# One activation table set named at the start, and logarithm and exponential of a half back to back, in a quantised vision-transformer layer

## The chip, the cores and the metric

The kernel runs on one core of one Trainium2 chip. The metric is the device time of one launch in microseconds. Three runs of the kernel before gave 240.67, 240.72 and 240.89 us, median 240.72 us.

## What is computed

64 images of 64x64x3 are cut into 16x16 patches, embedded into 192 channels and given a class token: 64 sequences of 17 tokens. One attention layer with 12 heads of 16 channels and one mixture-of-experts layer (8 experts, the likeliest one for each token) follow. The attention is quantised to 8 bits, and its softmax is a piecewise integer one:

```
x_int = x / scale;  x_int = x_int - max(x_int)
q = floor(x_int / x0_int);  r = x_int - x0_int * q
z = r * (r + b_int) + c_int
exp_int = floor(z * exp2(30 - q))
exp_sum = sum(exp_int)
sm  = round(exp_sum / exp_int)
big = floor(log2(sm)), rounded up from 1.5 on
attn = exp2(-big), or 0 where big >= 16
o = attn @ v
```

The part that matters here is `exp_sum / exp_int`: the kernel needs one over each of 119 x 2040 values.

## The kernel before, in words

Everything is written by hand as five instruction streams, one for each engine, with semaphores between them. There is no scheduler: the order in the source is the order on the engine. The stages are the embedding, layer norm and the product to queries, keys and values; the attention; the projection; routing; and 12 steps of expert products, of two units of 64 tokens each.

In the attention, 119 partitions hold the scores of 7 images, in 120 blocks of 17 scores. VectorE and ScalarE work on them in two halves of 60 blocks (1020 elements a partition). For each half ScalarE computes q (L1491) and the power (L1495), VectorE forms the exponential E (L1095, L1100, L1103; `e_ready` counts the finished halves). ScalarE then takes the logarithm of E into Y0 (L1505) and the exponential of minus that in place (L1508), which is 1/E; `y0_ready` counts halves. VectorE sums E over rows (L1107) and goes on in three parts: 60, 36 and 24 blocks (L1114 to L1120, `p_ready`); the first needs the first half of Y0 alone, the others the second.

Beside this the values v have to be turned. TensorE transposes them in 14 groups of 10 or 4 images (L660), into three banks of PSUM in rotation, and ScalarE copies each group out (L1469, `v_out(n)`, `v_exp_ready`). A group may be transposed once the copy three groups earlier is done. Between the logarithms of the two halves stand the copies `v_out(3)` and `v_out(4)`, behind the exponentials `v_out(5)` to `v_out(13)`. On TensorE 36 matmuls whose results nobody reads (`warm(36, 0)`, L494) stand ahead of group 8. After group 13 come 12 such matmuls, then a wait for all 14 copies and for the first `p_ready`, then the transposes of the probabilities (L670), 12 more idle matmuls, and the products of probabilities and values (L677, 128 of them).

ScalarE's functions come from tables that hold a set of functions. In the kernel before no set is named: the compiler puts a load (ACT_TABLE_LOAD) in front of each function that the loaded set lacks. There are four: ahead of the first copy (L1344), of the logarithm (L1505), of the exponential (L1508) and of Gelu (L1545). The short exponential of the routing (L1544) uses the set loaded at L1508.

Of the kernel before, what the change touches and what calls it, by code (L numbers as in the profile page):

```python
# [8 lines left out]
ACT = mybir.ActivationFunctionType  # L9
# [17 lines left out]
def tally(sem):  # L27


    count = [0]  # L30

    def mark(instruction):
        instruction.then_inc(sem, 1)
        count[0] += 1
        return count[0]

    return mark, lambda: count[0]


def vit_tower(nc, x, cls_tok, tok_w, tok_b, w_qkv, b_qkv, w_proj, b_proj, ws, bs, w1, b1, w2, b2, out):  # L40
    B, IMG, _, CH = x.shape
    PATCH = 16
    SIDE = IMG // PATCH
# [15 lines left out]
    R = GI * N  # L59
# [13 lines left out]
    with ExitStack() as ctx:  # L73
# [3 lines left out]
        def sem(name):  # L77
            return ctx.enter_context(nc.semaphore(name))
# [155 lines left out]
        def bank_b(b):  # L234
# [6 lines left out]
        vec, act_s, pool_s = sem("vec"), sem("act_s"), sem("pool_s")  # L241
# [15 lines left out]
        attn_scaled, xi_ready, q_ready, e_ready, y0_ready, power_ready, p_ready, pt_psum, pt_ready_v, pt_ready_a, av_psum = (sem(n) for n in (  # L257
            "attn_scaled", "xi_ready", "q_ready", "e_ready", "y0_ready", "power_ready", "p_ready", "pt_psum", "pt_ready_v", "pt_ready_a", "av_psum"))
# [70 lines left out]
        def experts_of(engine, t):  # L329
            _, values = nc.values_load_multi_w_load_instructions(unit_expert[0:1, 2 * t:2 * t + 2], engines=[engine],  # L330
                                                                 min_val=0, max_val=E - 1)
            return [bass.ds(e, 1) for e in values]
# [493 lines left out]
        def _(v):  # L826
# [249 lines left out]
            LH = L // 2  # L1076
            V_, E_, Y0, W_ = soft
            VI, _, QQ, WI = soft_i

            def half(ap, i):  # L1080
# [250 lines left out]
        def _(act):  # L1331
            mark, _ = tally(act_s)
# [9 lines left out]
            def pack(j):  # L1342
                act.wait_ge(x_in[j // SIDE], 16)
                act.copy(x_c[:, j, :].rearrange("p (r s) -> p r s", s=SEG),  # L1344
                         x_sb[:, j // SIDE, :, j % SIDE, :]).then_inc(packed_a, 1)

            def patches_out(j):
                act.wait_ge(xt_psum, j + 1)
                if j >= 2:
                    act.wait_ge(embed_psum, j - 1)  # L1350
                act.copy(x_t[j % 2].rearrange("p k t -> p (k t)"),
                         ps[:, 2 * (j % 2):2 * (j % 2) + 2, :].rearrange("p b c -> p (b c)")[:, 0:KC * 128]).then_inc(xt_ready, 1)
# [21 lines left out]
            def round_weights(chunks):  # L1374
                for c in chunks:
                    act.activation(w_v[h96, c], w_row[h96, c], ACT.Identity, bias=magic_c[h96],
                                   scale=w_inv[h96, c:c + 1]).then_inc(w_rounded, 1)

            pack(1)
            patches_out(0)  # L1380
            pack(3)
# [61 lines left out]
            for n, (c, a, b) in enumerate(((0, 0, part), (2, 0, part), (0, part, T), (2, part, T), (3, 0, T), (1, 0, T),  # L1443
                                           (4, 0, T), (5, 0, T))):
                if n in (1, 2, 3):
                    h0_out(n + 1)
                act.activation(y_sb[h96, c, a:b], y_sb[h96, c, a:b], ACT.Identity, bias=magic_c[h96],
                               scale=q_y[1][h96]).then_inc(y_rounded, 1)
# [16 lines left out]
            def v_out(n):  # L1465
                g, b0 = n // 7, (n % 7) * VB
                m = min(VB, B - b0)
                act.wait_ge(v_psum, n + 1)
                act.copy(v_exp[0:M, g, b0:b0 + m, :],  # L1469
                         bank_b(5 + n % 3)[0:M, 0:m * HALF].rearrange("p (b c) -> p b c", c=HALF)).then_inc(v_exp_ready, 1)  # L1470

            LH = L // 2
            V_, E_, Y0, _ = soft
# [7 lines left out]
                           scale=q_a[1][0:R]).then_inc(attn_scaled, 1)  # L1481
            act.activation(v3[:, 0:2], sv[:, 0:2], ACT.Identity, bias=magic_c[0:R], scale=q_a[1][0:R])
            act.activation(v3[:, 2], sv[:, 2], ACT.Identity, bias=magic_c[0:R],
                           scale=q_a[1][0:R]).then_inc(attn_scaled, 1)
            act.activation(v3[:, 3:5], sv[:, 3:5], ACT.Identity, bias=magic_c[0:R],
                           scale=q_a[1][0:R]).then_inc(attn_scaled, 1)
# [11 lines left out]
                    v_out(2)  # L1498

            for i in range(2):  # L1500
                if i == 1:
                    v_out(3)
                    v_out(4)
                act.wait_ge(e_ready, i + 1)
                n = mark(act.activation(Y0[0:R, i * LH:(i + 1) * LH], E_[0:R, i * LH:(i + 1) * LH], ACT.Ln))  # L1505
            act.wait_ge(act_s, n)
            for i in range(2):
                act.activation(Y0[0:R, i * LH:(i + 1) * LH], Y0[0:R, i * LH:(i + 1) * LH], ACT.Exp,  # L1508
                               scale=-1.0).then_inc(y0_ready, 1)
            for n in range(5, 14):  # L1510
                v_out(n)
            def turned(out, in_, scale):
# [10 lines left out]
            for t in range(2):  # L1523
                for g in range(2):
                    i = 4 * t + 2 * g
                    act.activation(o_v[h96, g, t * T // 2:(t + 1) * T // 2].rearrange("p (s t) -> p s t", s=2),
                                   ps[h96, i:i + 2, 0:AVI * N], ACT.Identity, bias=magic_c[h96],
                                   scale=q_o[1][h96]).then_inc(o_rounded, 1)
# [10 lines left out]
            for a, b, _ in PROJ[0::2]:  # L1539
                act.activation(proj_t[h96, :, a:b], proj_t[h96, :, a:b], ACT.Identity, bias=magic_c[h96],  # L1540
                               scale=q_p[1][h96]).then_inc(proj_rounded, 1)
# [90 lines left out]
```

## Time and profile before

| | |
|---|---|
| median of three runs | 240.72 us |
| the profiled execution, whole | 242.04 us |
| its span, first to last instruction | 240.3 us |
| around the span | 1.74 us |
| TensorE busy | 183.7 us (76%) |
| VectorE busy | 170.8 us (71%) |
| ScalarE busy | 141.6 us (59%) |
| GpSimd busy | 37.4 us (16%) |
| mean granted clock of TensorE | 0.813 |

Times in rows are microseconds from the start of the span. A row of the timeline gives start, duration (of a merged row: from the first start to the last end), engine, line, operation, what it writes and reads, and how many; in brackets the idle time before it and what ended it. Neighbours on one engine overlap by about 0.1 us. In the chain of waits a row is start, length, engine and tile. PEclk is the granted clock of TensorE: 1.00 is 2.4 GHz and 0.50 is 1.2 GHz. PEld is TensorE's load of weights.

### The profile page before, as it was taken

What the parts mean: (1) busy time and instruction counts of PE and PEld (TensorE: products, weight loads), DVE (VectorE), ACT (ScalarE), POOL (GpSimd) and SP (SyncE); (2) the same over time, 40 slices, a digit from 0 to 9 for tenths busy, and PEclk for the clock granted to TensorE, in tenths of its full rate; (3) what the DMA queues carried; (4) which work ended last, traced back from release to release, by engine and by line L of the source; (5) the groups of instructions that cost most, each with busy time, mean ns of one, the idle gap of its engine ahead of it and who ended that gap; (6) DMA issues with size and microseconds to landing.
All of it is one profiled execution on the core that took longest, in us unless ns stands there. A gap on an engine that the chain in (4) does not pass through costs nothing.

```text
span 240.3 us, 4434 instructions
## 1 busy us (share of the span) xinstructions
PE 183.7 (76%) x1567; PEld 140.7 (59%) x1567; DVE 170.8 (71%) x435; ACT 141.6 (59%) x199; POOL 37.4 (16%) x61
## 2 busy tenths in 40 slices
PE   2699999999599944297990612398779999999970
PEld 2588887545499944186990312384446656556650
DVE  3555466799799889979837989882637777666741
ACT  2526770699598999998202830224666766777610
POOL 8500103100000000000000001267111111112211
PEclk9999999799955555568555665599999999999996
DMA  6969950000299200000002990012510000000000
GB/s 246 313 225 319 314 100 6 1 0 3 51 337 327 74 1 0 0 3 3 0 3 75 338 425 16 1 45 77 146 52 19 19 16 15 3 16 20 18 25 0
DMA packets 15864, 21.95 MB, mean 91 GB/s; under 512 B 1152, under 2 KB 15042, under 8 KB 15458
## 3 DMA queue, kind: packets, MB, share of 16 engines
q1 hardware_dynamic: 13616, 19.31, 25.4%
q0 software_dynamic: 992, 1.69, 2.2%
q10 hardware_dynamic: 1234, 0.65, 1.0%
q8 instruction: 13, 0.21, 0.4%
q14 instruction: 9, 0.07, 0.1%
HBM read 18.76 MB, written 3.24 MB: 92 GB/s over the span
## 4 chain that ended last, share of the span: by engine, by line
PE 52%; DVE 23%; ACT 13%; DMA 4%; issue 3%; POOL 1%; ACTq 1%; DVEq 0%; POOLq 0%
PE ps L799 9%; PE ps L536 7%; PE ps L777 6%; PE ps L642 5%; DVE small L942 5%; DVE small L943 5%; DMA area_d<-in_L_tok_W_dram 4%; PE ps L787 4%; ACT area_d L1469 4%; PE ps L772 4%; PE ps L677 3%; PE ps L524 2%; PE ps L628 2%; PE ps L537 2%; PE ps L591 1%
## 5 line engine op out<-in xcount | busy, mean ns | idle before, releaser
L1278 DVE TENSOR_TENSOR area_a<-ps,area_d 64x384 f32<-64x384 f32 x48 | 26.7, 555 | 10.3 <-PE ps L779 9.2
L799 PE MATMUL ps<-w_sb,area_a 128*64 x144 | 25.5, 327 | 2.0 <-issue 1.1
L801 PE MATMUL ps<-area_c,area_a 128*64 128x192 f32 x144 | 25.5, 327 | 0.0
L799 PEld LDWEIGHTS ps<-w_sb,area_a 128*64 128x64 f32 x144 | 19.6, 137 | 8.3 <-issue 6.1
L660 PE MATMUL ps<-identb,area_a 96*102 96x96 bf16 x128 | 11.1, 257 | 12.7 <-ACT area_d L1469 10.4
L478 POOL DMA_INDIRECT out_dram<-area_a x12 | 11.7, 973 | 56.0 <-DVE area_a L1293 56.0
L1560 ACT ACTIVATE area_a<-ps 128x768 f32<-128x768 f32 x12 | 9.7, 811 | 18.0 <-PE ps L787 18.0
L591 PE MATMUL ps<-w_sb,w_t 96*96 96x512 bf16 (+1 forms) x108 | 19.4, 333 | 0.6 <-DVE w_sb L892 0.6
L801 PEld LDWEIGHTS ps<-area_c,area_a 128*64 128x64 f32 x144 | 19.6, 137 | 0.0
L536 PE MATMUL ps<-area_d,area_a 128*128 128x192 f32 x96 | 17.2, 329 | 1.5 <-DMA area_d<-in_L_tok_W_dram 1.5
L779 PE MATMUL ps<-area_a 128*64 128x384 f32 x48 | 18.1, 499 | 0.0
L777 PE MATMUL ps<-w_sb,area_a 128*64 x48 | 18.0, 499 | 0.0
L660 PEld LDWEIGHTS ps<-identb,area_a 96*102 96x102 bf16 x128 | 9.7, 170 | 14.1 <-ACT area_d L1469 11.2
L1369 ACT ACTIVATE area_a<-ps,small 96x512 f32<-96x512 f32 x12 | 14.9, 1280 | 4.5 <-PE ps L591 4.4
L1571 ACT COPY area_a<-w_rest 128x384 f32 x24 | 11.1, 509 | 9.7 <-issue 9.7
L536 PEld LDWEIGHTS ps<-area_d,area_a 128*128 128x128 f32 x96 | 15.4, 190 | 1.7 <-issue 1.7
L494 PE MATMUL ps<-ones_b 128*128 128x128 bf16 x124 | 12.6, 292 | 4.3 <-POOL smalli L428 4.3
L591 PEld LDWEIGHTS ps<-w_sb,w_t 96*96 96x96 bf16 x108 | 10.9, 129 | 8.5 <-issue 2.0
L453 POOL PARTITION_ALL_REDUCE small<-small x3 | 1.2, 417 | 85.2 <-DVE small L971 85.2
L494 PEld LDWEIGHTS ps<-ones_b 128*128 128x128 bf16 x124 | 11.9, 139 | 4.3 <-POOL smalli L428 4.3
L1578 ACT COPY area_c<-w_sb 128x1152 f32 x12 | 13.8, 1148 | 0.0
L942 DVE TENSOR_REDUCE small<-area_a 96x1 f32<-96x544 f32 (+2 forms) x17 | 11.5, 674 | 3.2 <-ACT area_a L1369 2.7
(244 smaller groups left out, 443.6 us busy)
## 6 DMA issues: line engine op xcount, KB each, us to landing
w_sb<-in_L_ffn_W_dram SPq DMA_DIRECT2D x6, 768.0 KB, 9.2
area_a<-in_x_dram SPq DMA_DIRECT2D x2, 1536.0 KB, 9.9
w_sb<-in_L_ffn_W_dram SPq DMA_DIRECT2D x2, 1536.0 KB, 12.6
area_d<-in_L_ffn_b_dram SPq DMA_DIRECT2D x1, 3072.0 KB, 14.6
w_rest<-in_L_ffn_W_dram SPq DMA_DIRECT2D x2, 768.0 KB, 16.0
slots<-area_c SPq DMA_DIRECT2D x1, 1176.0 KB, 6.8
area_a<-slots SPq DMA_DIRECT2D x1, 784.0 KB, 4.6
area_c<-in_L_ffn_b_dram SPq DMA_DIRECT2D x1, 768.0 KB, 8.1
```

Of the source, the lines that this page charges most:

```text
L494: pe.matmul(ps[:, bank, 0:128], ones_b[:, :], ones_b[:, :], start=True, stop=True)
L536: pe.matmul(ps[:, 4 + j % 2, 0:C], x_t[j % 2][:, k, :], tokw_sb[:, k, :], start=k == 0, stop=False)
L591: mm = pe.matmul(ps[0:HALF, bank, col:col + b - a], w_t[:, k, c * HALF:(c + 1) * HALF], x_part[0:HALF, q, k, a:b], start=n == 0, stop=n == 5)
L660: mm = pe.transpose(bank_b(5 + n % 3)[0:M, (b - b0) * HALF:(b - b0 + 1) * HALF], v_exp_t[0:HALF, g, b, :, :], identb[0:HALF, 0:HALF])
L777: pe.matmul(ps[unit(0), 2 * k + a, 0:FH], xg_t[k][:, a, unit(0)], w1_sb[:, even, half], start=False, stop=True)
L779: pe.matmul(ps[unit(1), 2 * k + a, 0:FH], xg_t[k][:, a, unit(1)], w1_odd[k][:, half], start=False, stop=True).then_inc(g1_psum, 1)
L799: pe.matmul(ps[unit(0), Y_BANK, 0:C], h_t[k][:, f, unit(0)], w2_sb[:, even, f, :], start=f == 0, stop=f == FC - 1)
L801: mm = pe.matmul(ps[unit(1), Y_BANK, 0:C], h_t[k][:, f, unit(1)], w2_odd[k][:, f, :], start=f == 0, stop=f == FC - 1)
L942: mark(v.tensor_reduce(stat[p, 0, 1 + i:1 + i + n], values, AX.X, ALU.max))
L1278: v.tensor_tensor(g_sb[k][unit(u), a * FH:(a + 1) * FH], ps[unit(u), 2 * k + a, 0:FH], b1_rows[unit(u), e[u], a * FH:(a + 1) * FH], ALU.ad ...
L1369: act.activation(y_half(t, c).rearrange("p (b n) -> p b n", n=N)[:, :, 1:N].rearrange("p b (h w) -> p w b h", w=SIDE), ps[h96, c, 0:IMAGES ...
L1578: act.copy(w2_odd[t % 2], w2_sb[:, odd, :, :]).then_inc(w2_odd_ready, 1)
```

## The change

A table set that holds both logarithm and exponential is named ahead of ScalarE's first copy. In the softmax the exponential of a half follows its logarithm at once, and the two copies of values stand behind the exponential of the first half.

```
+            act.preload_act_table_set("natural_log_exp_and_others")
             pack(1)
...
             for i in range(2):
-                if i == 1:
+                act.wait_ge(e_ready, i + 1)
+                n = mark(act.activation(Y0[0:R, i * LH:(i + 1) * LH], E_[0:R, i * LH:(i + 1) * LH], ACT.Ln))
+                act.wait_ge(act_s, n)
+                act.activation(Y0[0:R, i * LH:(i + 1) * LH], Y0[0:R, i * LH:(i + 1) * LH], ACT.Exp,
+                               scale=-1.0).then_inc(y0_ready, 1)
+                if i == 0:
                     v_out(3)
                     v_out(4)
-                act.wait_ge(e_ready, i + 1)
-                n = mark(act.activation(Y0[0:R, i * LH:(i + 1) * LH], E_[0:R, i * LH:(i + 1) * LH], ACT.Ln))
-            act.wait_ge(act_s, n)
-            for i in range(2):
-                act.activation(Y0[0:R, i * LH:(i + 1) * LH], Y0[0:R, i * LH:(i + 1) * LH], ACT.Exp,
-                               scale=-1.0).then_inc(y0_ready, 1)
```

ScalarE's order in the softmax, before (L1505 is the logarithm, L1508 the exponential, L1469 a copy of values):

```order
67 L1495 ACTIVATE area_c<-area_c,small 119x1020 [waits q_ready]
68 L1505 ACT_TABLE_LOAD
69 L1505 ACTIVATE area_c<-area_c 119x1020 [waits e_ready]
70 L1469 COPY area_d<-ps 102x960 [waits v_psum] x2
71 L1505 ACTIVATE area_c<-area_c 119x1020 [waits e_ready]
72 L1508 ACT_TABLE_LOAD
73 L1508 ACTIVATE area_c<-area_c 119x1020 [waits act_s]
74 L1508 ACTIVATE area_c<-area_c 119x1020
75 L1469 COPY area_d<-ps 102x960 [waits v_psum]
```

and now (L1503 is the logarithm, L1505 the exponential, L1470 a copy of values):

```order
67 L1496 ACTIVATE area_c<-area_c,small 119x1020 [waits q_ready]
68 L1503 ACTIVATE area_c<-area_c 119x1020 [waits e_ready]
69 L1505 ACTIVATE area_c<-area_c 119x1020 [waits act_s]
70 L1470 COPY area_d<-ps 102x960 [waits v_psum] x2
71 L1503 ACTIVATE area_c<-area_c 119x1020 [waits e_ready]
72 L1505 ACTIVATE area_c<-area_c 119x1020 [waits act_s]
73 L1470 COPY area_d<-ps 102x960 [waits v_psum]
```

Both loads are gone, and the first exponential has moved ahead of two copies and of the second logarithm. At the start of the program the load has only another line, in the same place on ScalarE:

```order
 L1340 DMA pay<-in_cls_tok_dram 64x192
-L1344 ACT_TABLE_LOAD
+L1379 ACT_TABLE_LOAD
 L1344 COPY area_c<-area_a 128x768
 L1351 COPY area_a<-ps 128x768
```

The load ahead of Gelu stays where it was, and no other engine's instructions move.

## Rows read from the trace of the kernel before

**Rows 1.** The page: granted clock in 40 slices of 6.0 us; the chain by engine.
```profile
PEclk9999999799955555568555665599999999999996
...
PE 52%; DVE 23%; ACT 13%; DMA 4%; issue 3%; POOL 1%; ACTq 1%; DVEq 0%; POOLq 0%
```

**Rows 2.** The chain of waits, 86 to 135 us: start, length, what.
```profile
105.96 6.78 ACT area_d L1469 x9
...
115.22 2.49 PE ps L677 x32
...
123.95 0.41 DVE area_a L1131
```

**Rows 3.** ScalarE's timeline (the copy at 107.92 is `v_out(8)`).
```profile
4.30 1.28 ACT L1344 ACT_TABLE_LOAD   x1 [4.30 <-issue]
7.57 0.83 ACT L1344 COPY area_c<-area_a 128x768 f32<-128x768 f32 x1 [1.99 <-DMA area_a<-in_x_dram]
...
96.48 1.15 ACT L1495 ACTIVATE area_c<-area_c,small 119x1020 int32<-119x1020 int32 x1
97.64 1.28 ACT L1505 ACT_TABLE_LOAD   x1
98.93 1.05 ACT L1505 ACTIVATE area_c<-area_c 119x1020 f32<-119x1020 f32 x1
99.89 1.80 ACT L1469 COPY area_d<-ps 102x960 bf16<-102x960 bf16 x2
...
102.67 1.28 ACT L1508 ACT_TABLE_LOAD   x1
103.96 2.00 ACT L1508 ACTIVATE area_c<-area_c 119x1020 f32<-119x1020 f32 x2
...
107.92 0.98 ACT L1469 COPY area_d<-ps 102x960 bf16<-102x960 bf16 x1
...
113.48 1.22 ACT L1513 ACTIVATE area_a<-ps 102x595 bf16<-102x595 bf16 x2 [0.75 <-PE ps L670]
```

**Rows 4.** VectorE's timeline, 96 to 111 us.
```profile
96.26 1.28 DVE L1103 SCALAR_TENSOR_TENSOR area_c<-area_a,small,area_c 119x1020 f32<-119x1020 f32 x1
...
100.09 1.28 DVE L1103 SCALAR_TENSOR_TENSOR area_c<-area_a,small,area_c 119x1020 f32<-119x1020 f32 x1
...
105.11 1.22 DVE L1114 TENSOR_TENSOR area_a<-area_c 119x1020 f32<-119x1020 f32 x1 [1.38 <-ACT area_c L1508]
...
110.33 0.69 DVE L1120 TENSOR_SCALAR area_a<-area_a 119x1020 int32<-119x1020 int32 x1
```

**Rows 5.** TensorE's timeline, 95 to 115 us.
```profile
95.36 1.10 PE L660 MATMUL ps<-identb,area_a 96*102 96x96 bf16 x10 [2.22 <-ACT area_d L1469]
...
102.71 3.79 PE L494 MATMUL ps<-ones_b 128*128 128x128 bf16 x36
...
109.82 0.67 PE L660 MATMUL ps<-identb,area_a 96*102 96x96 bf16 x10 [0.19 <-ACT area_d L1469]
...
112.78 1.16 PE L670 MATMUL ps<-identb,area_a 119*102 119x119 bf16 x10 [1.04 <-ACT area_d L1469]
113.74 1.48 PE L494 MATMUL ps<-ones_b 128*128 128x128 bf16 x12
```

**Rows 6.** Busy time (and count) by engine in stretches, granted clock, DMA share, GB/s.
```profile
106.09:112.92 6.83, 4.78 (x75) 3.93 (x73) 6.59 (x9) 6.64 (x9) 0.00 (x0) 1.00 0.00 0
112.92:126.50 13.58, 13.58 (x160) 13.46 (x159) 8.52 (x22) 1.99 (x3) 0.00 (x0) 0.50 0.01 2
150.00:157.29 7.29, 3.38 (x45) 3.38 (x46) 6.12 (x32) 1.75 (x3) 1.65 (x2) 0.50 0.00 1
157.29:163.20 5.91, 5.01 (x30) 4.25 (x27) 4.60 (x20) 1.88 (x4) 4.40 (x5) 1.00 0.17 55
```

**Rows 7.** TensorE's timeline, 157 to 164 us.
```profile
157.38 4.92 PE L745 MATMUL ps<-pay,area_a 128*128 128x196 f32 x26
163.20 0.44 PE L757 MATMUL ps<-ident,area_a 128*128 128x128 f32 x2 [0.90 <-DVE area_a L1266]
```

## The prediction

> **What bounds the kernel now.** I read the page's shares first, then the chain of waits, then the timelines of the three engines round the softmax, then the granted clock by stretches. The chain is mostly TensorE and VectorE, ScalarE has 13% of it [rows 1]; the averages say nothing of the place that changes, so it has to be read there. From the end of the second power (96.48 + 1.15 = 97.63) to the last copy of values (105.96 + 6.78 = 112.74) ScalarE works without a gap, and the chain runs through it [rows 2, 3]: load, logarithm, two copies, logarithm, load, two exponentials, nine copies. Behind that TensorE takes over: transposes of the probabilities from 112.78, idle matmuls, then the products from 115.22 on, until VectorE gets the last piece at 123.95 [rows 2, 5]. VectorE waits once, 1.38 us for the first exponential, and has the first probabilities ready at 110.33 + 0.69 = 111.02, 1.76 us before TensorE starts on them [rows 4, 5]. So what ends last at that door is the fourteenth copy on ScalarE, not VectorE.
>
> **The load at the start.** It stays in its place, ends at 4.30 + 1.28 = 5.58, and the copy behind it waits for images until 7.57 [rows 3]. Cost nothing; its cover is 1.99 us. Three of the four loads take the same 1.28 us in these rows, so that another set is loaded should not lengthen it.
>
> **The two loads taken away.** On ScalarE alone 2 x 1.28 = 2.56 us go [rows 3]. The logarithm of the first half then stands at 97.64 instead of 98.93; its input was ready at 96.26 + 1.28 = 97.54 [rows 4], so it doesn't wait. It ends at 98.69, the exponential (half of 2.00, so about 1.04 with the overlap) at 99.75, the two copies run from 99.66 to 101.46. The second logarithm needs VectorE's 100.09 + 1.28 = 101.37 [rows 4]: ready in time, by 0.1 us. Logarithm and exponential end near 103.5, against 103.96 + 2.00 = 105.96 before. ScalarE is 2.45 us ahead there; the missing 0.1 is an overlap lost at each of the new waits. Those waits (exponential behind its own logarithm) were there before for the pair as a whole; behind the first are now the two copies, which TensorE waits for, and they come at 99.66 instead of 99.89, so none of them is late.
>
> The Trainium skill (ScalarE: Activation LUTs, What ACT_TABLE_LOAD costs) gives a switch as the load of about 1.28 us and a drain of about 1.38 us. By it the two switches would be an estimated 5.3 us. The trace doesn't agree: between 97.63 and 98.93 there is room for the load alone [rows 3].
>
> **VectorE.** Its row sums end at 105.11 - 1.38 = 103.73, and the first half of 1/E is now ready at 99.75. So its wait of 1.38 us goes whole, its chain of L1114 to L1120 comes 1.4 us earlier, and the first probabilities are ready at 109.6. The second half is needed at 110.94 - 1.4 = 109.5, long after 103.5.
>
> **What holds ScalarE back again.** This is where most of the 2.45 us stays. Copies 5, 6 and 7 have their input and run from 103.4 to about 105.7. Copy 8 needs group 8 of TensorE, and that stands behind the 36 idle matmuls: 102.71 + 3.79 = 106.50 [rows 5]. They follow group 7, which follows copy 4, so they move only with that copy, by 0.24 us, and end at 106.26. Ten transposes take 0.67 us at the full clock, 1.10 at half [rows 5]; the rise was at 106.09 [rows 6], so copy 8 starts at about 106.97, against 107.92 [rows 3]. From there all is copies at ScalarE's own pace, as before. Gain at the last copy: 0.95 us; it ends at 111.8. VectorE's 109.6 lies before it, so TensorE starts on the probabilities at 111.83, not 112.78. The bounds of this term: 0.5 (transposes at half clock) to 1.0.
>
> **The clock behind it.** The granted clock fell from 1.00 to 0.50 at 112.92, 0.14 us after the transposes of the probabilities began [rows 5, 6]; so these took 1.16 us and the 12 idle matmuls 1.28 more, and the products began at 115.22, though ScalarE's copies were done at 113.48 + 1.22 = 114.70 [rows 2, 3]. If the fall comes at the same moment of the run, work that starts 0.95 us earlier has one more microsecond at full clock: transposes done at 112.5, most idle matmuls before 112.92, ScalarE's two copies over at about 113.5, products from 113.6 or 113.7. That is 1.5 us ahead of 115.22: 0.95 from the copies and 0.55 from the clock. The products then run at half clock as before: the stretch 112.92 to 126.50 is 13.58 us of TensorE without a gap [rows 6], VectorE's last part is ready 1.4 us earlier too (its input isn't wanted until 123.44), so the end of the products and VectorE's 123.95 move by the whole 1.5.
>
> **Everything later** hangs on VectorE's results one after another and moves with it. The load ahead of Gelu stays. One place can give back: the rank products and 28 idle matmuls ahead of the expert stage begin 1.5 us earlier, while the clock rose at 157.29 [rows 6]. If the rise stays there, 1.4 us of the filling products run at half clock and lose 0.7 us; they have 0.90 us of slack before the tokens are turned at 163.20 [rows 7]. Cost nothing, with 0.2 to spare.
>
> **The sum.** The profiled execution: 242.04 - 1.5 = 240.5, a span of 238.8. That execution was 1.3 us above the median of the runs; I put the difference on the median: 240.72 - 1.5 = 239.2 us.
>
> **The rivals.**
> *Only the copies count.* If in the timed runs the clock falls before the transposes of the probabilities in both kernels, or after them in both, nothing comes from it: -0.95, and -0.5 if the rise at 106.09 is late. 239.8 to 240.2 us. For it: a time 1.3 us under the profiled one may mean another state of the clock. Against: the three runs agree within 0.22 us.
> *The clock holds through the products.* With the probabilities' transposes closer behind, the fall could come later. Against it: TensorE stood idle for 1.04 us ahead of 112.78 and the fall came right behind that [rows 5, 6], and this gap stays. If the full clock held for half of its 6.83 us more, to about 116.3, some 2.7 us of products would run at it; transposes went from 1.10 to 0.67 with it, so these 2.7 us do the work of 4.4 and about 1.7 us more are gained: -3.2, 237.5 us.
> *Hidden anyway.* ScalarE's gain is all eaten by the idle matmuls, for instance because copy 4 isn't earlier. Against: the copies behind 106.97 have no other cover. 240.6 us.
> *Slower: the clock rises later ahead of the experts.* The filling products (4.92 us at full clock) would take up to twice that; less 0.90 of slack that costs up to 4.0 us, so 240.72 - 1.5 + 4.0 = 243.2. It wins over the gain when more than 4.8 us of filling run at half clock (2.4 lost less 0.9 slack). Against: TensorE is then busy without a gap from the rank products on, and in this trace such a stretch brought the rise [rows 6].
> *The change doesn't do what it says* (copies missing from the named set, so loads come back): the order of the changed program has two loads instead of four, so no chance of its own.
>
> **Chances.** Forecast (1.2 to 1.8 us gained) 55%; copies only 20%; clock holds 12%; hidden 7%; slower 6%. About 0.5 us (0.2%) is what a measurement of this kernel can tell. The copies-only case reaches into "same" at its upper end with a few of its chances, while most of it is faster. Range: from the case where the clock holds to the upper end of copies only, 237.4 to 240.2.
>
> **What the profile after will show.** No load between 90 and 150 us; VectorE's L1114 without idle time, near 103.7; ScalarE with a gap of about 1.2 us ahead of one copy, put down to the transposes, which is the new wait; last copy out by 111.8; L670 ten in well under 1.16 us; products from about 113.6; the expert stage with the same step and 1.5 us earlier. A clock that rises later than 106.1, or falls before 111.8, would make it wrong; so would the idle matmuls not starting before 102.7.

## The result, and the profile after

The changed kernel took 238.38 us (median of 22 executions, 235.97 to 242.21) against 239.84 us of the kernel before (22 executions, 238.53 to 242.45; the three known beforehand are among them). The ratio is 0.9919, with a 95% interval of 0.9894 to 0.9945: faster by 1.3 to 2.5 us. The ratio leaves out executions over 1.5% above a kernel's fastest, which takes out five of the changed kernel's and one of the other's and so favours the change; with all of them the means are 238.76 and 240.12 us, 1.4 us (±0.8) apart, and 1.3 us (±0.8) without the three known beforehand.

The spread is far wider than the three runs known beforehand showed (0.22 us). It runs through everything below, so differences of under 1 us between kernels stand on the traces and not on the times.

The profiled execution after took 240.85 us, its span 239.1, against 242.04 and 240.3. Each is above its kernel's median, by 2.5 and by 2.2 us, so the two traces show where the time goes rather than how much the median gains. Granted clock in 40 slices, then the chain by engine:

```profile
PEclk9999999999755555559555555579999999999998
...
PE 58%; DVE 23%; ACT 11%; issue 3%; POOL 2%; ACTq 0%; DVEq 0%; POOLq 0%
```

ScalarE's timeline (L1503 is the logarithm, L1505 the exponential, L1470 a copy of values), which answers to [rows 3]:

```profile
97.35 1.05 ACT L1503 ACTIVATE area_c<-area_c 119x1020 f32<-119x1020 f32 x1
98.44 1.05 ACT L1505 ACTIVATE area_c<-area_c 119x1020 f32<-119x1020 f32 x1
99.40 1.80 ACT L1470 COPY area_d<-ps 102x960 bf16<-102x960 bf16 x2
...
102.26 1.05 ACT L1505 ACTIVATE area_c<-area_c 119x1020 f32<-119x1020 f32 x1
103.22 2.18 ACT L1470 COPY area_d<-ps 102x960 bf16<-102x960 bf16 x3
107.15 4.78 ACT L1470 COPY area_d<-ps 102x960 bf16<-102x960 bf16 x6 [1.75 <-PE ps L660]
112.49 1.22 ACT L1513 ACTIVATE area_a<-ps 102x595 bf16<-102x595 bf16 x2 [0.56 <-PE ps L670]
```

No load is left here. Both exponentials are done at 103.31, where the second was done at 105.96 before. Then three copies, and a new wait of 1.75 us for TensorE's transposes: copy 8 starts at 107.15 and the last ends at 111.93, against 107.92 and 112.74.

TensorE's timeline, answering to [rows 5]:

```profile
102.21 4.04 PE L494 MATMUL ps<-ones_b 128*128 128x128 bf16 x36
106.05 2.79 PE L660 MATMUL ps<-identb,area_a 96*102 96x96 bf16 x40
...
111.98 0.73 PE L670 MATMUL ps<-identb,area_a 119*102 119x119 bf16 x10 [1.04 <-ACT area_d L1470]
112.55 0.83 PE L494 MATMUL ps<-ones_b 128*128 128x128 bf16 x12
113.76 2.41 PE L677 MATMUL ps<-area_a,area_d 102*96 102x17 bf16 x32 [0.38 <-ACT area_a L1513]
...
116.63 5.26 PE L677 MATMUL ps<-area_a,area_d 102*96 102x17 bf16 x64
```

The 36 idle matmuls end at 106.25 and the transposes come behind them: that is ScalarE's new wait. The chain of waits, which ran through ScalarE alone here before, now goes over TensorE to copy 8:

```profile
102.41 3.84 PE ps L494 x36
106.25 0.88 PE ps L660 x10
107.15 4.79 ACT area_d L1470 x6
```

VectorE, answering to [rows 4], no longer waits ahead of L1114 and gets the last probabilities 1.54 us earlier than at 123.95 [rows 2]:

```profile
103.55 1.22 DVE L1114 TENSOR_TENSOR area_a<-area_c 119x1020 f32<-119x1020 f32 x1
...
122.41 0.41 DVE L1131 TENSOR_SCALAR area_a<-ps 102x476 bf16<-102x476 bf16 x1 [4.66 <-PE ps L670]
```

The clock by stretches, answering to [rows 6]: the rise is now at 107.38, the fall at 114.21, the last rise at 158.58 instead of 157.29.

```profile
98.62:107.38 8.76, 6.62 (x66) 6.49 (x67) 8.55 (x8) 6.98 (x9) 0.00 (x0) 0.50 0.01 2
107.38:114.21 6.83, 5.04 (x85) 4.40 (x85) 6.56 (x11) 5.77 (x8) 0.00 (x0) 1.00 0.01 2
114.21:128.00 13.79, 10.74 (x132) 10.63 (x130) 8.48 (x21) 0.77 (x1) 0.25 (x2) 0.50 0.00 1
150.00:158.58 8.58, 6.23 (x54) 6.24 (x55) 7.45 (x37) 1.75 (x3) 2.35 (x3) 0.50 0.04 14
```

And the filling products ahead of the experts, answering to [rows 7]: 6.25 us instead of 4.92, so that the tokens are turned 1.22 us earlier than at 163.20, not 1.54.

```profile
155.89 6.25 PE L745 MATMUL ps<-pay,area_a 128*128 128x196 f32 x26
161.98 0.38 PE L757 MATMUL ps<-ident,area_a 128*128 128x128 f32 x2
```

### The profile page after: what moved, and what is told of

The parts are those of the page before. It is cut to its first block, busy times and chain, and to the rows that moved or that the text cites. A ratio compares the mean times of both kernels' runs of the same rounds, so it can differ in the third digit from the quotient of the medians.

```text
span 239.1 us, 4432 instructions
## 1 busy us (share of the span) xinstructions
PE 184.1 (77%) x1567; PEld 142.3 (60%) x1567; DVE 171.0 (72%) x435; ACT 139.1 (58%) x197; POOL 37.3 (16%) x61
## 4 chain that ended last, share of the span: by engine, by line
PE 58%; DVE 23%; ACT 11%; issue 3%; POOL 2%; ACTq 0%; DVEq 0%; POOLq 0%
PE ps L799 10%; PE ps L536 7%; PE ps L777 7%; PE ps L642 5%; DVE small L942 5%; DVE small L943 5%; PE ps L787 4%; PE ps L772 4%; PE ps L745 3%; PE ps L677 3%; ACT area_d L1470 3%; PE ps L494 3%; PE ps L524 2%; PE ps L628 2%; PE ps L537 2%
## 5 line engine op out<-in xcount | busy, mean ns | idle before, releaser
L591 PE MATMUL ps<-w_sb,w_t 96*96 96x512 bf16 (+1 forms) x108 | 17.7, 314 | 0.6 <-DVE w_sb L892 0.6
L660 PEld LDWEIGHTS ps<-identb,area_a 96*102 96x102 bf16 x128 | 10.3, 180 | 12.8 <-ACT area_d L1470 9.9
L591 PEld LDWEIGHTS ps<-w_sb,w_t 96*96 96x96 bf16 x108 | 10.2, 123 | 7.5 <-DVE w_sb L892 1.1
```

The costliest lines, as they stand in the source:

```text
L591: mm = pe.matmul(ps[0:HALF, bank, col:col + b - a], w_t[:, k, c * HALF:(c + 1) * HALF], x_part[0:HALF, q, k, a:b], start=n == 0, stop=n == 5)
L660: mm = pe.transpose(bank_b(5 + n % 3)[0:M, (b - b0) * HALF:(b - b0 + 1) * HALF], v_exp_t[0:HALF, g, b, :, :], identb[0:HALF, 0:HALF])
```

## The experiments

The open questions were: which part of the change brings the gain, what holds ScalarE back, what a switch of tables costs, and what the clock does. There are ten experiments, e1 to e10: eight further kernels, the changed kernel once more (e8) and one of the eight twice (e3, e10). The theory: ScalarE lay on the path, two loads of 1.28 us are gone, the 36 idle matmuls keep more than half of that, and the clock decides the rest. The rivals: the new order is what gains; a switch costs more than its load; the idle matmuls matter for the clock and not for holding ScalarE.

The table gives, for each, the mean of all its executions, the difference to the mean of the kernel before, run beside it, with its 95% interval (Student's t, which is wide for six executions), and from its trace three times. The mean of the kernel before was 240.12 us beside the first row of the changed kernel, 239.95 beside e1 to e4, 240.49 beside e5 to e8 and 240.31 beside e9 and e10. The three times are: from VectorE's first `scalar_tensor_tensor` of the softmax (L1089; 90.20 us in the trace before), at which the traces are lined up, to the end of the last copy of values and to the start of the products; and how long the products take up to the start of the last 32 of them.

| kernel | mean us (runs) | against before | last copy | products start | they take |
|---|---|---|---|---|---|
| before (first trace) | | | 22.5 | 24.8 | 8.7 |
| changed (first trace) | 238.76 (22) | -1.4 ±0.8 | 21.9 | 23.8 | 8.4 |
| changed again, e8 | 238.62 (6) | -1.9 ±2.3 | 20.8 | 22.6 | 7.1 |
| e1 set only | 239.19 (12) | -0.8 ±0.9 | 21.0 | 22.9 | 7.0 |
| e2 order only | 242.78 (6) | +2.8 ±1.7 | 25.4 | 27.2 | 7.8 |
| e3 changed, no 36 | 236.51 (6) | -3.4 ±1.0 | 20.2 | 22.3 | 6.8 |
| e10 the same again | 237.64 (6) | -2.7 ±1.3 | 20.2 | 22.3 | 6.2 |
| e4 changed, 36 at group 6 | 236.61 (6) | -3.3 ±1.1 | 20.2 | 22.2 | 4.9 |
| e5 before, no 36 | 239.51 (12) | -1.0 ±0.9 | 22.6 | 25.0 | 6.0 |
| e6 set only, no 36 | 237.82 (6) | -2.7 ±1.6 | 21.1 | 23.2 | 6.9 |
| e7 load in the gap | 239.27 (12) | -1.2 ±1.2 | 21.5 | 23.9 | 8.7 |
| e9 no idle matmuls | 239.75 (12) | -0.6 ±0.7 | 20.2 | 22.3 | 8.7 |

### One part alone: the set, and the order

e1 is the kernel before with one line more:

```
+            act.preload_act_table_set("natural_log_exp_and_others")
             pack(1)
```

> The set is named at the start, the order of before is kept (logarithm, two copies, logarithm, two exponentials). Theory (the loads are the gain, the new order is not): two loads in the program; copies 3 and 4 follow the first logarithm, so the 36 idle matmuls start about 1 us earlier than in the changed kernel and copy 8 is held less; the last copy of values ends 0.3 us before that of the changed kernel, VectorE's L1114 has no idle time either. 1.5 to 2.3 us under the kernel before. Rival (the order brings part of the gain, since VectorE gets the first exponential earlier): VectorE's L1114 waits and the gain is under 1 us.

```profile
101.77 1.05 ACT L1506 ACTIVATE area_c<-area_c 119x1020 f32<-119x1020 f32 x1 [1.06 <-DVE area_c L1103]
102.85 2.00 ACT L1509 ACTIVATE area_c<-area_c 119x1020 f32<-119x1020 f32 x2
104.75 6.86 ACT L1470 COPY area_d<-ps 102x960 bf16<-102x960 bf16 x9
```

The trace has most of what the theory said: the second logarithm waits 1.06 us for VectorE, the copies then run without a gap, and the last ends 1.5 us earlier than before (21.0 against 22.5, counted from L1089). VectorE's L1114 had no idle time, which the rival wanted. The time doesn't bear the sum out: 239.22 us median against 239.33, ratio 0.9997 (0.9962 to 1.0031), by all executions 0.8 us less. That is short of the 1.5 to 2.3 expected, and with ±0.9 it may be no gain at all. So a cleaner path in one trace did not become an equally clean gain over executions; why the medians hardly differ is not shown. Against the changed kernel (e8 included) e1's mean is 0.5 us (±0.8) more, so the times can't tell whether the new order adds to the set.

e2 is the changed kernel without that line.

> The new order without the named set: five loads in the program instead of four, each exponential and logarithm of the softmax with one of its own. Theory (a switch costs 1.28 us and nothing beside): four loads of 1.28 between 97 and 109 us, the last copy of values 2.5 to 3.0 us later than before, 242.5 to 243.5 us where before is 240.2. Rival (a switch has a drain of some 1.4 us beside the load): gaps beside the loads, and 5 us slower or more.

ScalarE's timeline:

```profile
98.47 1.28 ACT L1502 ACT_TABLE_LOAD   x1
99.76 1.05 ACT L1502 ACTIVATE area_c<-area_c 119x1020 f32<-119x1020 f32 x1
100.84 1.28 ACT L1504 ACT_TABLE_LOAD   x1
102.13 1.05 ACT L1504 ACTIVATE area_c<-area_c 119x1020 f32<-119x1020 f32 x1
...
104.91 1.28 ACT L1502 ACT_TABLE_LOAD   x1
```

A load follows the work before it within 0.03 us (99.76 + 1.05 = 100.81) and the work behind it follows at once (100.84 + 1.28 = 102.12). So a switch costs 1.28 us here and no more. The softmax has four loads where the kernel before has two, and the last copy ends 2.8 us later than before, near the 2 x 1.28 us of the two further ones. The whole program has six loads, not the five expected: the one at the start, these four and the one ahead of Gelu. The time is 2.8 us (±1.7) over before and 4.0 us (±1.7) over the changed kernel, from which it differs in the named set alone. The order alone is a loss; it needs the set.

### What holds ScalarE: the idle matmuls

e3 takes two lines out of the changed kernel, e4 changes one; e5 and e6 take the same two out of the kernel before and out of e1.

```
 # e3, e5, e6
-                    if n == 8:
-                        warm(36, 0)
 # e4
-                    if n == 8:
+                    if n == 6:
```

> The changed kernel without the 36 idle matmuls ahead of group 8 of the transposes. Theory (they hold ScalarE back again): the gap of 1.75 us ahead of copy 8 goes, the last copy ends about 1.5 us earlier than in the changed kernel; but the clock stays at 0.50 in the stretch of the transposes and of the probabilities, so these take longer and the products start only 0.5 to 1.0 us earlier. 0 to 1 us under the changed kernel. Rival (ScalarE is held by something else): the gap stays.

> The changed kernel without the 36 idle matmuls once more, since six executions are few where the clock moves each by up to 2 us. Theory: 3 to 4 us under the kernel before on the same chip, as the first time (236.2 against 239.3 us median), with the clock rising between 107 and 112 us. Rival (the first time was lucky with the clock): less than 2 us.

e3, ScalarE and TensorE:

```profile
103.36 6.94 ACT L1468 COPY area_d<-ps 102x960 bf16<-102x960 bf16 x9
...
104.36 4.92 PE L658 MATMUL ps<-identb,area_a 96*102 96x96 bf16 x54 [1.80 <-ACT area_d L1468]
...
111.39 0.90 PE L494 MATMUL ps<-ones_b 128*128 128x128 bf16 x12
112.41 1.61 PE L675 MATMUL ps<-area_a,area_d 102*96 102x17 bf16 x32
```

The gap is gone: nine copies in one piece. The transposes run at half clock (54 in 4.92 us) and still keep up with the copies. The gain was larger than forecast. A likely reason is that the clock came later and lay over the products: 32 of them in 1.61 us (1.59 in e10) instead of 2.41 in the changed kernel's first trace. But e8, the second trace of the changed kernel, has 1.61 as well, so this is not shown to come from the missing 36. Over both sets of runs, 12 executions with a mean of 237.1 us stand against 28 of the changed kernel with 238.7: 1.7 us (±0.9) less. e10 by itself is 2.7 us (±1.3) under before, short of the 3 to 4 expected, and its clock rose at 112.8, outside the 107 to 112 expected.

> The changed kernel with the 36 idle matmuls ahead of group 6 instead of group 8, where TensorE stands idle for 4.2 us waiting for copy 3. Theory: they run under that wait, copy 8 is not held, the clock is at 1.00 for groups 8 to 13, the last copy ends 1.5 us earlier than in the changed kernel, near 110.3. Where the clock then falls decides the rest: 0.5 to 1.5 us under the changed kernel. Rival: the idle matmuls end later than the wait and hold groups 6 and 7; no gain.

TensorE of e4:

```profile
103.55 4.91 PE L660 MATMUL ps<-identb,area_a 96*102 96x96 bf16 x54 [2.23 <-ACT area_d L1470]
...
113.36 3.02 PE L677 MATMUL ps<-area_a,area_d 102*96 102x17 bf16 x64
```

Under the wait for copy 3 the 36 cost nothing, and the last copy ends as without them (20.2). One thing expected was wrong: the clock was at 1.00 from 99.9 to 103.3 only and had fallen again before groups 8 to 13, which took the 4.91 us of half clock. It rose anew at 110 and held over the 64 products (3.02 us instead of 5.26). It is 2.1 us (±1.0) under the changed kernel, more than the 0.5 to 1.5 expected. In time it equals e3 (0.1 us ±1.1), so the 36 show no worth in this place either.

> The kernel before, without the 36 idle matmuls. In it ScalarE is not held by them (they end at 106.50, the copy they follow at 106.80), so this takes only the clock away. Theory (they cost the changed kernel 2.2 us by holding ScalarE): no gain here, 0 to 1 us slower than before, since groups 8 to 13 take 1.10 us each at half clock against copies of 0.85. Rival (their timing makes the full clock fall too early, and the products of probabilities and values pay for it): a gain of 1 to 2 us here too, with the full clock later in the trace, over the products.

ScalarE, then TensorE, of e5:

```profile
106.59 6.93 ACT L1467 COPY area_d<-ps 102x960 bf16<-102x960 bf16 x9
...
107.58 4.91 PE L658 MATMUL ps<-identb,area_a 96*102 96x96 bf16 x54 [3.95 <-ACT area_d L1467]
...
115.89 1.68 PE L675 MATMUL ps<-area_a,area_d 102*96 102x17 bf16 x32
```

Here the last copy doesn't move (22.6 against 22.5): in the kernel before the 36 held nobody, as the theory has it. But the products are faster here too (1.68 us for 32), and by the means it is 1.0 us (±0.9) under before, by the ratio it is equal (0.999, 0.9947 to 1.0032). So the rival may have a share, of 0 to 1 us: the 36 may also bring the clock too early. What is left of the 1.7 us in the changed kernel, an estimated 1 us, is the hold. The traces bracket that: without the 36 the last copy ends 1.8 us earlier than in the first trace of the changed kernel and 0.6 us earlier than in the second.

> The set is named, the order of before is kept, the 36 idle matmuls are gone. Tells what the new order is worth where nothing holds ScalarE: the last copy ends about 0.9 us later than with the new order (the second logarithm waits 1.0 us for VectorE with nothing of ScalarE's left to do). Theory: 0.5 to 1.0 us above the changed kernel without idle matmuls, which had 236.2. Rival (the order is worth nothing): the same within 0.3 us.

ScalarE of e6:

```profile
102.17 1.05 ACT L1504 ACTIVATE area_c<-area_c 119x1020 f32<-119x1020 f32 x1 [1.06 <-DVE area_c L1101]
...
105.16 6.94 ACT L1468 COPY area_d<-ps 102x960 bf16<-102x960 bf16 x9
```

The second logarithm waits 1.06 us for VectorE as in e1, and the last copy ends at 21.1, 0.95 us after e3's 20.2. The mean is 0.7 us (±1.6) over that of e3 and e10. So the trace shows the new order to be worth 0.95 us once nothing holds ScalarE, and the times neither contradict it nor show it; with the 36 in place no worth of it shows (e1's last copy was even 0.9 earlier than the changed kernel's in its first trace and 0.3 later than in its second).

### A load more, in the gap

e7 is the changed kernel with a further load:

```
             for n in range(5, 14):
+                if n == 8:
+                    act.preload_act_table_set("exp_and_others")
                 v_out(n)
```

> The changed kernel with one more table load (a set with the exponential, which the routing then uses) between copies 7 and 8 of the values, where ScalarE waited 1.75 us for the transposes. Theory (ScalarE is held by TensorE there): the load of 1.28 us lies in the gap, the last copy ends where it did, the time is that of the changed kernel within the spread. Rival (a switch costs more than its load): copy 8 is later by 0.9 us and the time too.

```profile
103.45 2.18 ACT L1470 COPY area_d<-ps 102x960 bf16<-102x960 bf16 x3
105.65 1.28 ACT L1512 ACT_TABLE_LOAD   x1
106.94 4.78 ACT L1470 COPY area_d<-ps 102x960 bf16<-102x960 bf16 x6
...
107.96 0.67 PE L660 MATMUL ps<-identb,area_a 96*102 96x96 bf16 x10 [0.79 <-ACT area_d L1470]
```

Not clean. The load lay where ScalarE would have waited, but in this execution the clock rose early, the idle matmuls were done at 105.75, and TensorE had to wait 0.79 us for ScalarE instead. The last copy came at 21.5, between the two traces of the changed kernel (21.9 and 20.8). The load is hidden where the clock is late and costs up to 0.7 us where it is early; the time, 0.5 us (±1.1) over the changed kernel's, tells neither.

### The changed kernel again

This is e8.

> The changed kernel itself, once more, for a second execution with a profile and for the comparison on the same chip. Theory: copy 8 starts 0.5 to 1.0 us earlier than before counted from VectorE's first L1089, with a gap of 1.3 to 1.8 us ahead of it; time 1.0 to 1.9 us under before; the clock rises and falls at other moments of the program than in the first trace, and the products take another time for it.

TensorE, then ScalarE, then TensorE:

```profile
102.24 3.25 PE L494 MATMUL ps<-ones_b 128*128 128x128 bf16 x36
...
106.00 4.78 ACT L1470 COPY area_d<-ps 102x960 bf16<-102x960 bf16 x6 [0.57 <-PE ps L660]
...
112.62 1.61 PE L677 MATMUL ps<-area_a,area_d 102*96 102x17 bf16 x32 [0.38 <-ACT area_a L1513]
```

The stretch in which its clock rose (a mean of 0.75, so the rise is in its middle):

```profile
104.00:105.00 1.00, 1.00 (x17) 1.00 (x15) 0.96 (x2) 1.00 (x3) 0.00 (x0) 0.75 0.00 0
```

The same program, with the clock up from 104.5 on. The 36 take 3.25 us instead of 4.04, ScalarE waits 0.57 us instead of 1.75, the products start 1.2 us earlier counted from L1089. Copy 8 came 1.7 us earlier than before by that count and the gap was 0.57, outside what was expected (0.5 to 1.0, and 1.3 to 1.8); between these two traces of one program the hold is smaller where the clock rose earlier.

### No idle matmuls at all

e9 takes the two times 12 out of the changed kernel as well as the 36.

> The changed kernel without the 36 idle matmuls and without the two times 12 round the transposes of the probabilities. Theory (the clock is worth having over the products, and these 24 are what brings it there): ScalarE's copies end where they did without the 36, the clock stays at 0.50 through the products, 32 of which take 2.5 us instead of 1.6; 0.5 to 2 us above the kernel without the 36 alone. Rival (all idle matmuls only hold the work up): the same or faster.

```profile
112.67 2.73 PE L675 MATMUL ps<-area_a,area_d 102*96 102x17 bf16 x32 [0.81 <-ACT area_a L1509]
...
115.86 5.26 PE L675 MATMUL ps<-area_a,area_d 102*96 102x17 bf16 x64
```

```profile
112.67:121.40 8.73, 8.73 (x107) 8.73 (x108) 5.19 (x12) 0.77 (x1) 0.00 (x0) 0.50 0.01 2
```

The last copy ends as in e3 and the products start at the same point (22.3), but the clock is at 0.50 throughout and they take 8.7 us instead of 6.8 and 6.2. The mean is 2.7 us (±0.8) over e3 and e10, somewhat more than the 2 expected at most, and 1.0 us (±0.6) over the changed kernel. Its 12 executions lie closest together of all the kernels with as many, 238.99 to 240.52. So the 24 round the transposes are well spent and the rival falls; it is the 36 that are not. Which of the two times 12 pays was not tried.

## Why the prediction was right

- **The load at the start**: hidden, as forecast; no time from it.
- **ScalarE's own gain**: forecast 2.45 us at the end of the exponentials. 105.96 - 103.31 = 2.65, of which 0.22 came from a stage that began earlier (L1089 at 89.98 instead of 90.20): 2.43. The drain that the Trainium skill gives (ScalarE: Activation LUTs, What ACT_TABLE_LOAD costs), some 1.38 us beside the load, is in no trace here: neither at the two loads of the softmax before nor at e2's four.
- **VectorE**: no wait ahead of L1114, as forecast.
- **What holds ScalarE back again**: the mechanism was right and e3 shows it: the gap goes with the 36. The size wasn't. Copy 8 was forecast at 106.97, with 0.95 us gained. It came at 107.15, and less the 0.22 that is 0.55 gained, because the clock rose at 107.38 and not at 106.09, so the idle matmuls and the first transposes ran at half clock. The second trace had 1.7 us there. The forecast took one execution's clock for the program's. It had named a rise later than 106.1 as a sign that would make it wrong, and by that sign its account of this trace is wrong, though the time came out.
- **The clock behind it**: forecast as a fall at the same moment as before, 0.55 us gained. It fell at 114.21 instead of 112.92, so that the transposes and the 12 idle matmuls behind them ran at full clock. From the first transpose to the products the chain took 115.22 - 112.78 = 2.44 us before and 113.76 - 111.98 = 1.78 now: 0.66 us. The products started at 113.76, close to the 113.6 to 113.7 forecast, partly by luck. Of the 1.54 us at L1131, 0.58 come from the copies (0.95 forecast), 0.66 from the way to the products (0.55 forecast) and 0.08 from the products themselves; the remaining 0.22 are the stage that began earlier, which the forecast didn't have and no run ties to the change.
- **Everything later**: forecast at no cost, with 0.2 us to spare. The rise came at 158.58, 1.29 us later than before and not at the same moment, and the filling products lost 1.3 us, of which 0.3 came through (1.54 us gained at L1131, 1.22 at L757). This is the slower rival's mechanism, at a small size.
- **The sum**: a span of 238.8 forecast, 239.1 measured; 239.2 us forecast for the median, 238.38 measured. The median of before was itself 0.9 us lower with 22 executions than with three, and the difference is of that size. Putting the gain read from one execution onto the median of three was luck as much as reckoning. The gain, 1.5 forecast, was 1.4 (by the means, ±0.8) to 1.9 (by the ratio). Which part of the change brings it is shown in part: without the set the new order loses 2.8 us, so the set is needed; whether the order adds anything to it the times don't tell.
- **The rivals**: the three runs within 0.22 us were taken as a sign that the clock's moments are steady. They are not: counted from L1089 the rise came 17.4 us behind it in one trace of the changed kernel and 14.5 in the other, and 15.9 before. "Copies only" and "the clock holds" are therefore less alternatives than cases that executions of one kernel may fall into: in the first trace the full clock covered 0.45 us of the products, in the second 2.1 us.

## What to carry to other kernels

For two functions that alternate, look for one table set that holds both before touching their order: the order alone cost 2.8 us here, the set alone took both loads away. When an engine on the path gets faster, ask what stood just behind it with slack: here 36 idle matmuls that had held nobody by 0.3 us became the wait that kept 1.8 us of ScalarE's gain in one trace and 0.6 in the other, and taking them out gave a further 1.7 us (±0.9); the fastest versions run, e3 and e4, are about 3 us under before. Here idle matmuls paid right ahead of work whose time goes by the clock, and not ahead of work that another engine paces.

## What the hardware showed that was not expected

The same program had its clock changes at other moments in two executions: the rise in the attention stage came at 107.38 and 104.50 us in the two traces of the changed kernel, and the 36 idle matmuls took 4.04 and 3.25 us. The 28 executions of that kernel spread over 6.8 us (235.93 to 242.70), the 22 of the kernel before over 3.9, while the 12 of e9, whose trace never has the full clock in this stage, spread over 1.5 us. That the clock makes the spread is likely from this and not shown; e1, with the 36 in place, has 12 executions within 2.7 us. Three runs that agreed within 0.1% said nothing of that spread.
